# Single f32 and f32r products in place of products of high and low halves, and weights quantised without a round trip to DRAM, in a two-layer gated block on 8 cores

## What was changed

The weights go through the same 14 units, but stay in SBUF. VectorE subtracts the magic number (now negative, 24 times the power of two, in bf16) once, and writes the sum as bf16. TensorE multiplies this sum and the magic number itself, one after the other into the same PSUM place, by a diagonal matrix of the row's largest magnitudes, which turns, subtracts and scales at once; GpSimd makes the diagonal. ScalarE copies the result to `w0` or `w1` as f32r. For the activations of the feed-forward part both passes of the rounding stay on VectorE, and TensorE turns by the diagonal. Up and down are one f32r product each, and their factor of 448 squared is taken out by the activation that follows. The attention's projections are plain f32 products, with queries and keys already turned, head by head. Scores, exponentials and outputs go by groups of four heads. The mixing takes the transforms of a sequence's 64 rows instead of zero-padded ones of 128, and the router's two matrices are multiplied together first. Small operations with scalars became ones with tensors of constants. The lists of all engines are new; the end of TensorE's is shown.

```diff
-ROUNDER = 1.5 * 2.0 ** 20
+ROUNDER = -24.0
...
-    def rounded(dve, u):
-        r = u % RING
-        dve.wait_ge(prep_round, 2 * u + 1)
-        dve.tensor_tensor(u_scaled[:, r, :, :], u_scaled[:, r, :, :], u_power[:, :, :], ALU.subtract)\
-           .then_inc(prep_round, 1)
-    def dequantised(act, u):
-        r = u % RING
-        act.wait_ge(prep_round, 2 * u + 2)
-        for c in range(2 * KD):
-            last = act.activation(u_scaled[:, r, c, :], u_scaled[:, r, c, :], ACT.Copy, scale=u_scale[:, r, c:c + 1])
-        last.then_inc(prep_deq, 1)
-    def turn(pe, u, half):
-        r = u % RING
-        if half == 0:
-            pe.wait_ge(prep_deq, u + 1)
-        if 2 * u + half > 0:
-            pe.wait_ge(prep_T_sb, 2 * u + half)
-        if 2 * u + half in TURNED_BEFORE_CONTEXT:
-            before = TURNED_BEFORE_CONTEXT.index(2 * u + half)
-            pe.wait_ge((attn_kc_sb, attn_vc_sb)[before % 2], before // 2 + 1)
-        for k in range(KD):
-            last = pe.transpose(bank[7][:, k * P:(k + 1) * P], u_scaled[:, r, half * KD + k, :], ident)
-        last.then_inc(prep_T, 1)
-    def turned(act, u, half):
-        act.wait_ge(prep_T, 2 * u + half + 1)
-        if u >= 2:
-            act.wait_ge(prep_stored[u % 2], 16 * (u // 2))
-        act.copy(u_out[:, u % 2, half, :], bank[7][:, :]).then_inc(prep_T_sb, 1)
...
+    def scales(dve, first, units):
+        k = 3 * SCALE_CALLS.index((first, units))
+        rows = slice(first, first + units)
+        dve.wait_ge(prep_abs, first + units)
+        if first == 0:
+            dve.wait_ge(consts_ready, CONSTS)
+        few = guard[:, 0:units * CHUNKS].rearrange("p (u c) -> p u c", c=CHUNKS)
+        dve.tensor_tensor(u_largest[:, rows, :], u_abs[:, rows, :], few, ALU.max).then_inc(prep_scale, 1)
+        dve.wait_ge(prep_scale, k + 1)
+        dve.reciprocal(u_inv[:, rows, :], u_largest[:, rows, :]).then_inc(prep_scale, 1)
+        dve.wait_ge(prep_scale, k + 2)
+        few = to_fp8[:, 0:units * CHUNKS].rearrange("p (u c) -> p u c", c=CHUNKS)
+        dve.tensor_tensor(u_inv[:, rows, :], u_inv[:, rows, :], few, ALU.mult).then_inc(prep_scale, 1)
+    def diagonal(pool, u, half):
+        if 2 * u + half == 0:
+            pool.wait_ge(ident16_ready, 1)
+        pool.wait_ge(prep_scale, 3 * SCALED_BY[u] + 1)
+        if u >= 2:
+            pool.wait_ge(prep_T, 2 * (u - 2) + half + 1)
+        part = slice(half * KD, half * KD + KD)
+        pool.tensor_tensor(u_diag[:, u % 2, part, :], ident16[:, :].unsqueeze(1).broadcast_to([P, KD, P]),
+                           spread(u_largest[:, u, part]), ALU.mult).then_inc(prep_diag, 1)
+    def powers(dve, u):
+        dve.wait_ge(prep_scaled, 2 * u + 2)
+        if u >= 2:
+            dve.wait_ge(prep_T, 2 * (u - 2) + 2)
+        upper = u_x[:, u % XRING, :, :].bitcast(U16).rearrange("p k (c h) -> p k c h", h=2)[:, :, :, 1]
+        mine = u_power[:, u % 2, :, :]
+        dve.tensor_scalar(mine.bitcast(U16), upper, 0x7F80, None, ALU.bitwise_and).then_inc(prep_power, 1)
+        dve.wait_ge(prep_power, 2 * u + 1)
+        dve.tensor_scalar(mine, mine, LOWEST_EXPONENT, ROUNDER, ALU.max, ALU.mult).then_inc(prep_power, 1)
+    def added(dve, u):
+        dve.wait_ge(prep_power, 2 * u + 2)
+        if u >= 2:
+            dve.wait_ge(prep_T, 2 * (u - 2) + 2)
+        dve.tensor_tensor(u_q[:, u % 2, :, :], u_x[:, u % XRING, :, :], u_power[:, u % 2, :, :],
+                          ALU.subtract)\
+           .then_inc(prep_add, 1)
+    def turn(pe, u, half):
+        pe.wait_ge(prep_add, u + 1)
+        pe.wait_ge(prep_diag, 2 * u + half + 1)
+        if 2 * u + half:
+            pe.wait_ge(prep_T_sb, 2 * u + half)
+        for k in range(KD):
+            c = half * KD + k
+            to = bank[7][:, k * P:(k + 1) * P]
+            pe.matmul(to, u_q[:, u % 2, c, :], u_diag[:, u % 2, c, :], start=True, stop=False)
+            last = pe.matmul(to, u_power[:, u % 2, c, :], u_diag[:, u % 2, c, :], start=False, stop=True)
+        last.then_inc(prep_T, 1)
+    def turned(act, u, half):
+        act.wait_ge(prep_T, 2 * u + half + 1)
+        n = 2 * u + half
+        if n == KF:
+            act.wait_ge(updated["mix"], T)
+        act.copy(w0[:, n, :] if n < KF else w1[:, n - KF, :], bank[7][:, :]).then_inc(prep_T_sb, 1)
...
-    def product(pe, outs, stationary, moving):
-        for c in range(KD):
-            for a, b in THREE:
-                for n, o in enumerate(outs):
-                    last = pe.matmul(o, stationary[a](c), moving[b](c, n), start=(c == 0 and a == b == 0),
-                                     stop=(c == KD - 1 and a == 1))
-        return last
+    def keys(pe, to, tokens):
+        for g in range(KV):
+            at = Q + g * HD
+            for c in range(KD):
+                last = pe.matmul(to[0:HD, g * P:(g + 1) * P], wqkv[:, c, at:at + HD], tokens(c),
+                                 start=(c == 0), stop=(c == KD - 1))
+        return last
+    def values(pe, to, tokens):
+        for c in range(KD):
+            last = pe.matmul(to[:, 0:KV * HD], tokens(c), wqkv[:, c, Q + KV * HD:QKV],
+                             start=(c == 0), stop=(c == KD - 1))
+        return last
+    def queries(pe, t, g, heads):
+        n = t * KV + g
+        if heads[0] == 0:
+            pe.wait_ge(attn_nT_sb, t + 1)
+            if n == 0:
+                pe.wait_ge(q_loaded, 16)
+            if n >= 2:
+                pe.wait_ge(attn_q_sb, n - 1)
+            elif t == 0:
+                pe.wait_ge(updated["mix"], T)
+        for h in heads:
+            at = (g * GROUP + h) * HD
+            for c in range(KD):
+                last = pe.matmul(bank[n % 2][0:HD, h * P:(h + 1) * P], wqkv[:, c, at:at + HD], a_nT[:, c, :],
+                                 start=(c == 0), stop=(c == KD - 1))
+        if heads[-1] == GROUP - 1:
+            last.then_inc(attn_q, 1)
...
     def up(pe, t, g):
         a, b = GROUPS[g]
-        pe.wait_ge(w0_low[g % 2], g // 2 + 1)
-        for c in range(KD):
-            for i, j in THREE:
-                last = pe.matmul(bank[g][:, 0:(b - a) * P].rearrange("p (u n) -> p u n", n=P),
-                                 (f_xhi, f_xlo)[i][:, c, :], (w0_hi, w0_lo)[j][:, a:b, c * P:(c + 1) * P],
-                                 start=False, stop=(c == KD - 1 and i == 1))
-        last.then_inc(ffn_up, 1)
+        for c in range(KD):
+            last = pe.matmul(bank[n % 2][:, 0:(b - a) * P].rearrange("p (u n) -> p u n", n=P),
+                             f_xT[:, c, :], w0[:, a:b, c * P:(c + 1) * P], start=False, stop=(c == KD - 1))
+        last.then_inc(ffn_up, 1)
...
-    def low_x(dve, t):
-        dve.wait_ge(ffn_xT_hi, t + 1)
-        dve.tensor_tensor(f_xlo[:, :, :], bank[5][:, :].rearrange("p (k c) -> p k c", c=P),
-                          f_xhi[:, :, :].bitcast(F32), ALU.subtract).then_inc(ffn_xT_lo, 1)
-    def low_d(dve, t, g):
-        a, b = GROUPS[g]
-        dve.wait_ge(ffn_dT_hi, t * NG + g + 1)
-        dve.tensor_tensor(f_dlo[:, a:b, :],
-                          bank[5 + g % 2][:, 0:(b - a) * P].rearrange("p (k c) -> p k c", c=P),
-                          f_dhi[:, a:b, :].bitcast(F32), ALU.subtract).then_inc(ffn_dT_lo, 1)
-    def dequantise(pool, t, g):
-        a, b = GROUPS[g]
-        n = t * NG + g
-        pool.wait_ge(ffn_dq, n * DQ + DQ)
-        if t:
-            pool.wait_ge(ffn_dT, (t - 1) * NG + g + 1)
-        pool.tensor_tensor(f_scaled[:, a:b, :], f_scaled[:, a:b, :], spread(f_scale[:, a:b]), ALU.mult)\
-            .then_inc(ffn_deq, 1)
...
+    def turn_d(pe, t, g):
+        n = t * NG + g
+        pe.wait_ge(ffn_r, n * FR + FR)
+        pe.wait_ge(ffn_diag, n + 1)
+        if n:
+            pe.wait_ge(ffn_dT_sb, n)
+        if g == 0:
+            pe.wait_ge(ffn_xT_sb, t + 1)
+        a, b = GROUPS[g]
+        for c in range(a, b):
+            last = pe.matmul(bank[5][:, (c - a) * P:(c - a + 1) * P], f_q[:, c, :], f_diag[:, c, :],
+                             start=True, stop=True)
+        last.then_inc(ffn_dT, 1)
+    def down(pe, t, g):
+        pe.wait_ge(ffn_dT_sb, t * NG + g + 1)
+        for c in range(*GROUPS[g]):
+            last = pe.matmul(bank[7 - t][:, :], f_dT[:, c, :], w1[:, c, :], start=False, stop=(c == KF - 1))
+        last.then_inc(ffn_down, 1)
+    def rounded(dve, t, g):
+        n = t * NG + g
+        a, b = GROUPS[g]
+        def done(k):
+            dve.wait_ge(ffn_r, n * FR + k)
+        dve.wait_ge(ffn_scaled, n + 1)
+        upper = f_s[:, a:b, :].bitcast(U16).rearrange("p k (c h) -> p k c h", h=2)[:, :, :, 1]
+        mine = f_power[:, a:b, :]
+        dve.tensor_scalar(mine.bitcast(U16), upper, 0x7F80, None, ALU.bitwise_and).then_inc(ffn_r, 1)
+        done(1)
+        dve.tensor_scalar(mine, mine, LOWEST_EXPONENT, ROUNDER, ALU.max, ALU.mult).then_inc(ffn_r, 1)
+        if t:
+            dve.wait_ge(ffn_dT, n - NG + 1)
+        done(2)
```

(189 more changed lines are left out.)

2001 lines of the change are left out of this document (847 added, 1154 removed).

## The program it belongs to

```python
def _autocorrelation(Q, K, V):                 # 8 heads of 64 channels, L = 64
    corr = ifft(fft(q) * conj(fft(k))).real
    w, idx = top_k(corr.transpose(0, 1, 3, 2), 8);  w = softmax(w)
    for i in range(8):
        out += w[..., i] * take_along_axis(v, minimum(idx[..., i] + pos, L - 1))

def _L0_ffn_ref(x, A_w, B_w, Wq_w, keys):      # 64 experts of rank 8, best 16
    gate = softmax over the 16 largest of (x @ Wq_w.T) @ keys.T
    return ((x @ A_w.T).reshape(..., 64, 8) * gate).reshape(..., 512) @ B_w.T * 2

def _L1_xattn_ref(latents, context, Wq, Wk, Wv, Wo):   # 16 heads, 4 KV, 96 wide
    hidden = concatenate([context, latents], axis=1)
    return softmax((latents @ Wq.T) (hidden @ Wk.T).T / sqrt(96)) (hidden @ Wv.T) @ Wo.T

def _quant_dequant_fp8(x):                     # per row and chunk of 128
    scale = maximum(amax(abs(xr)), 0.0001) / 448
    return (xr / scale).astype(float8_e4m3fn) * scale

def _L1_ffn_ref(X0, W0, bias0, W1, bias1):     # 512 -> 1792 -> 512
    D = gelu(qdq(bf16(X0)) @ qdq(W0).T + bias0)
    return qdq(bf16(D)) @ qdq(W1).T + bias1

x = x + tanh(g_xattn[0]) * _autocorrelation(_layernorm(x), ctx, ctx)
x = x + tanh(g_ffn[0]) * _L0_ffn_ref(_layernorm(x), ...)
x = x + tanh(g_xattn[1]) * _L1_xattn_ref(_layernorm(x), ctx, ...)
x = x + tanh(g_ffn[1]) * _L1_ffn_ref(_layernorm(x), ...)
```

## Where the time went without the edit

| what | us |
|---|---|
| measured time, median of 3 runs (lowest, highest) | 261.05 (258.07, 261.63) |
| span of the profiled execution, slowest core | 256.1 |
| TensorE busy | 209.1 |
| VectorE busy | 201.0 |
| ScalarE busy | 164.7 |
| GpSimd busy | 46.3 |
| three products of the attention's rows (L704) | 12.6 + 12.1 + 12.1 |
| three products of the attention's context (L704) | 5.7 + 5.4 + 5.4 |
| turns of queries and keys (L758, L772, L773) | 4.6 + 2.0 + 2.0 |
| turn of the weights, 112 transposes (L312) | 18.6 |
| second pass of the rounding on VectorE (L292) | 17.1 |
| last update of moe, start | 104.2 |
| last update of attn, start | 208.8 |

### Profiler output for the unedited kernel

How to read it: one execution, slowest core, us unless ns; L and a number is a source line. 1 busy time by engine, 2 the same in 40 slices (tenths; PEclk the granted TensorE clock), 3 DMA queues, 4 the chain that set the end, 5 groups by cost and what they waited for, 6 DMA issues and landing times.

```text
span 256.1 us, 3022 instructions; the slowest of 8 cores (253.2 to 256.1 us)
## 1 busy us (share of the span) xinstructions
PE 209.1 (82%) x898; PEld 139.4 (54%) x898; DVE 201.0 (78%) x382; ACT 164.7 (64%) x457; POOL 46.3 (18%) x44
## 2 busy tenths in 40 slices
PE   0269699899993999978879989994999981699991
PEld 0127273563562447968747756672666460468780
DVE  2578887899889499989999949989497999537730
ACT  2746568566964447999988999989647513233410
POOL 0101110104064100010000000010715351412243
PEclk9997869999998699999979999998699997599999
DMA  3999305980012024025893089251498000000001
GB/s 70 311 299 304 119 0 159 272 344 7 0 63 60 0 86 165 0 82 166 214 362 124 1 273 250 95 165 79 150 317 276 0 0 0 0 3 0 0 30 52
DMA packets 13858, 31.35 MB, mean 122 GB/s; under 512 B 1682, under 2 KB 1939, under 8 KB 13844
## 3 DMA queue, kind: packets, MB, share of 16 engines
q1 hardware_dynamic: 13844, 31.18, 38.5%
HBM read 23.31 MB, written 7.86 MB: 122 GB/s over the span
## 4 chain that ended last, share of the span: by engine, by line
DVE 36%; PE 15%; issue 13%; ACT 13%; POOL 4%; POOLq 1%; DVEq 0%; ACTq 0%
ACT u_scaled L299 4%; DVE u_scaled L286 3%; ACT u_scaled L267 3%; DVE u_scaled L292 3%; DVE prep_small L256 3%; DVE prep_small L253 3%; PE bank L1055 3%; PE bank L527 2%; DVE small L1168 2%; ACT a_p L872 2%; PE bank L796 2%; DVE wqkv_lo L1378 2%; DVE u_power L277 2%; PE bank L1031 2%; POOL w_lo L1226 2%
## 5 line engine op out<-in xcount | busy, mean ns | idle before, releaser
L267 ACT ACTIVATE u_scaled<-u_raw,prep_small 128x128 f32<-128x128 bf16 x112 | 35.4, 402 | 10.2 <-DVE prep_small L259 10.1
L299 ACT ACTIVATE u_scaled<-u_scaled,prep_small 128x128 f32<-128x128 f32 x112 | 34.3, 401 | 0.1
L224 POOL TENSOR_TENSOR rstd<-mv,eps_power 128x1 f32<-128x1 f32 x8 | 1.8, 225 | 132.3 <-DVE mv L212 132.3
L253 DVE TENSOR_REDUCE prep_small<-u_raw 128x8 f32<-128x1024 bf16 x14 | 17.0, 1214 | 9.6 <-DMA u_raw<-in_W 9.5
L796 PE MATMUL bank<-wo,a_o 128*128 128x512 f32 x48 | 22.2, 592 | 0.0
L312 PE MATMUL bank<-ident_sb,u_scaled 128*128 128x128 f32 x112 | 18.6, 292 | 4.2 <-ACT u_out L319 2.3
L319 ACT COPY u_out<-bank 128x512 f32<-128x512 f32 x28 | 16.6, 594 | 6.6 <-PE bank L312 6.5
L312 PEld LDWEIGHTS bank<-ident_sb,u_scaled 128*128 128x128 f32 x112 | 13.8, 149 | 12.7 <-issue 7.6
L292 DVE TENSOR_TENSOR u_scaled<-u_scaled,u_power 128x1024 f32<-128x1024 f32 x14 | 17.1, 1223 | 0.3
L286 DVE TENSOR_TENSOR u_scaled<-u_scaled,u_power 128x1024 f32<-128x1024 f32 x14 | 17.1, 1218 | 0.2
L1102 ACT ACTIVATE f_scaled<-f_act,small 128x128 f32<-128x128 bf16 x28 | 9.1, 392 | 12.4 <-DVE small L1171 12.4
(11 more groups left out here) (189 smaller groups left out, 549.5 us busy)
## 6 DMA issues: line engine op xcount, KB each, us to landing
dequantised<-u_out SPq DMA_DIRECT2D x14, 512.0 KB, 3.2
w<-dequantised SPq DMA_DIRECT2D x6, 1024.0 KB, 8.5
u_raw<-in_W SPq DMA_DIRECT2D x14, 256.0 KB, 4.6
wqkv<-in_Wqkv SPq DMA_DIRECT2D x1, 3072.0 KB, 15.9
wo<-in_Wo SPq DMA_DIRECT2D x1, 3072.0 KB, 15.2
wqkv<-in_Wqkv SPq DMA_DIRECT2D x1, 1536.0 KB, 11.0
low_a<-in_A SPq DMA_DIRECT2D x1, 1024.0 KB, 14.2
low_b<-in_B SPq DMA_DIRECT2D x1, 1024.0 KB, 16.3
```

Of the source, the lines that this page charges most:

```text
L253: dve.tensor_reduce(u_abs[:, r, :], u_raw[:, r, :, :], AX.X, ALU.max, apply_absolute_value=True)\
L267: last = act.activation(u_scaled[:, r, c, :], u_raw[:, r, c, :], ACT.Copy, scale=u_inv[:, r, c:c + 1])
L299: last = act.activation(u_scaled[:, r, c, :], u_scaled[:, r, c, :], ACT.Copy, scale=u_scale[:, r, c:c + 1])
```

## On the chip

Change in run time: -22.4%.

The kernel after takes 202.24 us (201.57 to 202.52), the one before, measured beside it, 260.86 us: a ratio of 0.776, with an interval of 0.771 to 0.781, or 58.6 us less. Some executions of these kernels take longer, at a lower granted clock on four or all of the cores; all ratios, and the times of the two variants of the kernel before, leave these out.

The account below looks back on a forecast made before the run. TensorE was taken to bound the kernel where the change acts most, VectorE and ScalarE following; stages of about 75, 95 to 100 and 34 us gave 206 us, TensorE's 160 us at 78% gave 205; range 190 to 223 us.

Parts of the forecast that it names:

- The time by stages: Whole span: experts' end about 75 us, attention about 95 to 100 us, end about 34 us, 206 us in all.
- reason for the first stage: Before attention: the stage ending at 104.9 us should shrink to about 75, since the splitting of weights goes.
- For the end: From the second tile's last norm: 44 us before the end, fewer products leave about 34.
- TensorE's saving: Feed-forward part: two of three products go, about 12.8 us each in up and 11.0 in down, 47.6 us together.
- The attention's projections: Attention on TensorE: short products (53.3 us) and turns (8.6 us) become f32 products of 60 us, nearly no change.
- TensorE's total: Whole kernel: TensorE's work should end near 160 us, from 209.1 us.
- The forecast's second sum: Whole kernel: TensorE's 160 us at a share of 78% give 205 us.
- The weights' turn: Weight preparation on TensorE: 112 transposes, 18.6 us, become 224 short bf16 products, put at the same time.
- ScalarE's relief: ScalarE, at 164.7 us, loses the dequantisation (34.3 us) and the high halves; about 130 us expected.
- all three loads have to fall: TensorE, VectorE and ScalarE (209.1, 201.0, 164.7 us): none has slack enough to carry the kernel alone.
- 130 us on each of the two: VectorE and ScalarE: each expected at about 130 us, from 201.0 and 164.7 us.
- The strongest way to the other side: 128-column products and bf16 pairs at twice the price, engines in untried order: adds 55 us, 262 us; slower 0.03.

## Looking back

### Why the time came out as predicted, and one of its sums did not

The main cause: the kernel no longer works in high and low halves. Put back into the kernel after, the passes that split the attention's weights and the context, with some products moved behind them, cost 26.2 us (228.43 against 202.24 us), and two further feed-forward products 20.8 us (223.06 us). Together with the old passes of the weights' preparation, 4.5 us alone, they took the kernel to 251.39 us, 49.2 of the 58.6 us by which it had become faster. The remaining 9.4 us (6 to 12 by the interval of that ratio) were not taken apart. In them lie the new lists, the stay of the weights in SBUF, the halved transforms, and an earlier start: the first work on the tokens begins at 3.8 us in place of 10.7. Against them stand the attention's projections, which became dearer (below).

Seen from the kernel before, the same work is worth less. With two feed-forward products and their low halves taken out it took 245.9 us, 12.5 us less, and with the attention's low halves out too 237.25 us, another 8.6 us. ScalarE's copies of the high halves stayed in those runs, the clock fell, and TensorE then waited 13.7 us for GpSimd's dequantisation of the activations, a pass that the kernel after does not have. So the halves explain most of the gain once the rest of the new kernel is there, and about 21 us without it.

**The time by stages held, and the reason for the first stage in part.** The forecast put the experts' end at 75 us, the attention at 95 to 100 us and the end at 34 us, 206 in all; measured were 68.9, 97.7 and 33.6 us of a span of 200.2, and 202.24 us of time. Its reason for the first stage was that the splitting goes, and with the passes back, late in the lists, that stage ends at 90.9 us. That is 22 of the 36 us by which it shrank. With all three parts back it ended at 90.2 us, still 14.7 us before the old kernel's 104.9. The forecast put nothing for what these 14 us come from; in the same stage TensorE does the mixing in 25.9 in place of 36.8 us, the experts in 20.4 in place of 23.0, and the work starts 7 us earlier. No run separates these. For the end the forecast named fewer products, and that is shown: with three in place of one the last stage took 49.7 in place of 33.6 us. How much the splitting passes cost depends on where they stand: with the same passes earlier in the lists the kernel took 240.03 us, as TensorE waited 14.0 us for VectorE's pass and the mixing waited behind TensorE. In the late place no engine's own share covers the 22 us: VectorE was busy 10.6 us more in the first stage, ScalarE 8.9 and GpSimd 9.2, and TensorE's granted clock was 0.88 in place of 1.00.

**TensorE's saving was mis-sized.** The forecast took 47.6 us off TensorE for two of three feed-forward products, as the sum of four groups' busy times. Those groups overlap. The timeline of the kernel before, at the down products (start, length, engine):

```profile
246.76 0.39 PE L1055 MATMUL bank<-w_hi,f_dlo 128*128 128x512 f32 x1
246.99 0.40 PE L1055 MATMUL bank<-w_hi,f_dhi 128*128 128x512 f32 x1
247.22 0.39 PE L1055 MATMUL bank<-w_lo,f_dhi 128*128 128x512 f32 x1
```

Each is shown 0.39 us long, and the next starts 0.23 us later. The Trainium skill, page Trainium Kernel Development and Optimization, section Performance Expectations, calls matmul busy time a bad metric for how close a kernel is to its roofline, because matmuls are pipelined. The trace shows the pipelining, with 0.39 against 0.23 us. Busy time of one line alone, with overlaps counted once, for L704 (attention's projections), L1031 (up) and L1055 (down) before:

```profile
0.00:256.10 256.10, 35.26 (x168) 0.93 0.39 122
...
0.00:256.10 256.10, 24.88 (x96) 0.93 0.39 122
...
0.00:256.10 256.10, 20.99 (x84) 0.93 0.39 122
```

Up and down had 45.9 us, where the six groups add up to 73.3, and have 18.3 us now: 27.5 us saved where 47.6 were forecast. Two products more in the kernel after added 25.4 us.

**The attention's projections are dearer, not equal.** They were put at 53.3 us before and 60 us after, almost balanced with the 8.6 us of turns they save. Counted once, the short products took 35.3 us and together with the turns of queries and keys 41.8 us; they became 55.3 us of f32 products (L721, L667, L673: 29.7, 14.8, 11.1), 13.5 us more. The price of the new products was nearly right, that of the old ones was again a sum of overlapping groups.

**TensorE's total, and luck.** TensorE ended at 174.8 us and not near 160. The two mis-sized terms alone would have left it above 190 us. It fell further because the mixing needs 10.9 us less, the experts 2.6 and the turns of the activations 2.3, which the forecast put at nothing. The forecast's second sum, 160 us at a share of 78%, met the time by luck: the work was 15 us more and the share 87%.

**The weights' turn.** The forecast left it at 18.6 us for twice the products, now short bf16 ones. Counted once, the 224 bf16 products take 17.6 us, so that step was right. The two group rows, 16.0 and 15.9 us, overlap almost wholly, which misled the experiment on it: with the magic number added on VectorE and one product in place of two, TensorE saved 4.1 us and the kernel took 205.82 us, 3.6 us more. So the subtraction on TensorE is a small gain: it spares VectorE a pass of 0.74 us per unit, and the first stage, a chain through VectorE, is 3.2 us shorter with it.

**ScalarE's relief was counted as needed, and half of it was not.** The forecast said that all three loads have to fall. With a pass added on VectorE the kernel took 205.82 us, and with 24 us put back on ScalarE as well 206.72 us, 0.9 us more. TensorE fills the stage in which ScalarE works most. ScalarE's load had fallen by 46 us in all, and the rest was not tested by itself. The forecast's 130 us on each of the two came out as 118.7 us on ScalarE and 148.9 us on VectorE.

**The strongest way to the other side,** products of 128 columns held by their weight loads, did not occur: 256 f32 instructions of the queries took 29.7 us, 0.116 us each, under the 0.127 us that the forecast took from the scores. The 55 us that the forecast put on it do not follow from its prices either: doubled, they add 48 us for 192 products at 0.25 us and 18.6 us for the bf16 pairs.

### What to carry to other kernels

Add up TensorE's work from the start-to-start spacing of matmuls, or from a line's busy time with overlaps counted once, never from the busy times of interleaved groups: here that made 27.5 us look like 47.6. A pass that gets operands ready can cost more than its length when it stands between a load and the first product that needs it, and most of all when unrelated work stands behind it in the same engine's list. Cut the span at the updates that both kernels share and forecast stage by stage; that sum was right to 2% where the sum by engines was off in several terms. And test a saving from both sides: feed-forward products and splitting passes were worth 47 us put back into the new kernel, and such as could be taken out of the old one 21 us.

### What the runs showed of the hardware

A short VectorE instruction can take many times its length while GpSimd reads tensors. In the kernel after, three steps on 128x4 elements start within 0.41 us:

```profile
150.40 0.16 DVE L1040 TENSOR_TENSOR f_largest<-f_abs,guard 128x4 bf16<-128x4 bf16 x1
150.59 0.18 DVE L1042 RECIPROCAL f_inv<-f_largest 128x4 f32<-128x4 bf16 x1
150.81 0.89 DVE L1044 TENSOR_TENSOR f_inv<-f_inv,to_fp 128x4 f32<-128x4 f32 x1
```

The first one releases GpSimd's product for the diagonal:

```profile
150.64 1.04 POOL L1084 TENSOR_TENSOR f_diag<-ident,f_largest 128x512 bf16<-128x512 bf16 x1 [7.96 <-DVE f_largest L1040]
```

The third ends with it, at 151.7 us, after 0.89 us; 2.1 us later, with GpSimd idle, the same step takes 0.16 us. With the splitting passes back in the late place, the norm for attention took 3.79 us where it takes 0.54, behind GpSimd's pass of 5.3 us over the queries' weights:

```profile
86.44 3.79 DVE L285 TENSOR_SCALAR a_n<-xs,mv,rstd 128x512 f32<-128x512 f32 x1
```

```profile
84.64 5.30 POOL L1173 TENSOR_TENSOR wqkv<-wqkv,zero 128x3072 f32<-128x3072 f32 x1
```

The norm ends at 90.23 us, 0.29 us after GpSimd's pass. This is one way in which a pass on GpSimd costs time on VectorE too. The Trainium skill, page SBUF — State Buffer, section SBUF: two separate sides, calls the port pair that both engines share an exclusive lock, held for a whole instruction by whichever starts first. It names VectorE's 2-port performance modes and, against a GpSimd instruction that reads SBUF, its forms with two SBUF inputs. The first place agrees: a form with two SBUF inputs ends with GpSimd's instruction. The second fits too, but has one tensor input and two per-row scalars, and no view shows in which mode it ran.

An instruction of 512 columns in f32r costs 0.21 us of TensorE as one more in a stream (25.4 us for 120, some of them narrower), though the trace shows it 0.39 us long. The bf16 products of 128 columns follow one another at 0.05 to 0.06 us, each shown 0.22 us long, weight loads included.
